# A graph and mixture-of-experts kernel: routing stages with all row gathers first, then all first scatters, then all second ones

### What does this kernel compute?

```python
# layer 0, graph step (of all edges only the first n are used)
xt = matmul(layernorm(x), weight).reshape(-1, heads, out_ch)
alpha = softmax(leaky_relu(alpha_l[row] + alpha_r[col], 0.01), axis=1)
x = x + broadcast(einsum('nh,nhd->nd', alpha[:n], xt[col[:n]]))
# layer 0, expert step: 6 experts, top 2 of a two-layer router
expert_logits = softmax(relu(f @ router_w1 + router_b1) @ router_w2 + router_b2)
top_w, top_i = top_k(expert_logits, 2)
x = x + sum(softmax(top_w) * three_layer_expert(f)[top_i])
# layer 1: graph attention over all edges, then 8 experts, top 2 of one gate product
gate_logits = layernorm(x) @ Wg + bg
top_w, top_i = top_k(gate_logits, 2)
x = x + sum(softmax(top_w) * two_layer_expert(layernorm(x))[top_i])
```

### Which lines change?

In a1 the gathered rows and scores of all 49 tiles get a buffer each, with one semaphore for each trip, so no gather waits for a buffer. In both routing stages GpSimd's order becomes: all gathers (a1 alone), the first scatters of all trips, the second scatters of all trips. The semaphore of the first scatters is now one for each trip. The token columns are rewritten by seven `move` calls behind VectorE's last trip and ahead of `tables`, which fills the tables of the expert stage. In a1 VectorE's loop over trips 1 to 3 is unrolled; in the other stages it stays a loop.

```diff
--- before.py
+++ after.py
@@ -398,8 +398,8 @@
             rhT = sb("rhT", [P, BODY, P])
             pR = [pb(f"pR{n}", [P, 512]) for n in range(2)]
         if pre == "attn0":
-            rows = sb("rows", [P, BODY, DIM + 4])
-            left = sb("left", [P, BODY, 4])
+            rows = sb("rows", [P, TILES, DIM + 4])
+            left = sb("left", [P, TILES, 4])
             z = sb("z", [P, BODY, 4])
             z1 = sb("z1", [P, BODY, 1])
             mix = sb("mix", [P, BODY, DIM])
@@ -411,7 +411,7 @@
 
         w_in = sem("w_in")
         w_ready = sem("w_ready")
-        gathered = [sem(f"gathered{j}", software=True) for j in range(BODY)] if pre == "attn0" else None
+        gathered = [sem(f"gathered{i}", software=True) for i in range(TRIPS)] if pre == "attn0" else None
         rows_in = sem("rows_in")
         rows_used = sem("rows_used")
         rstd_ready = sem("rstd_ready")
@@ -440,7 +440,7 @@
         ranks = sem("ranks")
         slots_ready = sem("slots_ready")
         moved = sem("moved")
-        sent = [sem(f"sent{k}", software=True) for k in range(2)] if routed else None
+        sent = [sem(f"sent{i}", software=True) for i in range(TRIPS + 1)] if routed else None
         count_in = sem("count_in")
         pad_made = sem("pad_made")
         ends_ready = sem("ends_ready")
@@ -597,11 +597,10 @@
 
                     for j in range(BODY):
                         t = i * BODY + j
-                        freed(gp, rows_used, max(0, t - BODY + 1))
-                        gp.indirect_dma_start(rows[:, j, :], None, K.T0,
-                                              bass.IndirectOffsetOnAxis(ap=K.dstI[:, t:t + 1], axis=0)).then_inc(gathered[j], 16)
-                        gp.indirect_dma_start(left[:, j, :], None, K.AL,
-                                              bass.IndirectOffsetOnAxis(ap=K.srcI[:, t:t + 1], axis=0)).then_inc(gathered[j], 16)
+                        gp.indirect_dma_start(rows[:, t, :], None, K.T0,
+                                              bass.IndirectOffsetOnAxis(ap=K.dstI[:, t:t + 1], axis=0)).then_inc(gathered[i], 16)
+                        gp.indirect_dma_start(left[:, t, :], None, K.AL,
+                                              bass.IndirectOffsetOnAxis(ap=K.srcI[:, t:t + 1], axis=0)).then_inc(gathered[i], 16)
 
                 def scatter(i, k):
 
@@ -611,7 +610,7 @@
                         gp.wait_ge(moved, i + 1)
                     for t in range(i * BODY, (i + 1) * BODY):
                         gp.indirect_dma_start(K.XS, bass.IndirectOffsetOnAxis(ap=K.POS[:, t, k:k + 1], axis=0),
-                                              Y[:, t, :], None).then_inc(sent[k], 16)
+                                              Y[:, t, :], None).then_inc(sent[i if k == 0 else TRIPS], 16)
 
                 if pre == "load":
 
@@ -628,17 +627,14 @@
                     gp.dma_start(K.X[0:TAIL, TILES - 1, :], x[full:NODES, :]).then_inc(x_in, 16)
                     edges.turn(gp)
 
-                late = 2 if pre == "attn0" else 0
-                for i in range(TRIPS + late + 1):
-                    if pre == "attn0" and i < TRIPS:
+                if pre == "attn0":
+                    for i in range(TRIPS):
                         gather(i)
-                    if routed and 0 <= i - late < TRIPS:
-                        scatter(i - late, 0)
-                    if routed and 0 <= i - late - 1 < TRIPS:
-                        scatter(i - late - 1, 1)
                 if routed:
                     for k in range(2):
-                        gp.wait_ge(sent[k], 16 * TILES)
+                        for i in range(TRIPS):
+                            scatter(i, k)
+                    gp.wait_ge(sent[TRIPS], 16 * TILES)
 
             @block.vector
             def _(v):
@@ -674,9 +670,8 @@
                         v.wait_ge(x_in, i * 16 + (32 if isinstance(i, int) and i == TRIPS - 1 else 16))
                         v.sem_inc(passed, 1)
                     if pre == "attn0":
-                        for j in range(BODY):
-                            v.wait_ge(gathered[j], i * 32 + 32)
-                        ch.link(nc.vector.tensor_tensor(z[:, :, :], left[:, :, :], rows[:, :, DIM:DIM + 4], ALU.add))
+                        v.wait_ge(gathered[i], 32 * BODY)
+                        ch.link(nc.vector.tensor_tensor(z[:, :, :], left[:, tiles(t0, BODY), :], rows[:, tiles(t0, BODY), DIM:DIM + 4], ALU.add))
                         ch.link(nc.vector.scalar_tensor_tensor(z[:, :, :], z[:, :, :], 0.01, z[:, :, :], ALU.mult, ALU.max))
                         ch.link(nc.vector.tensor_reduce(z1[:, :, :], z[:, :, :], AX.X, ALU.max))
                         nc.vector.tensor_tensor(z[:, :, :], z[:, :, :], z1[:, :, :].to_broadcast([P, BODY, 4]),
@@ -688,7 +683,7 @@
                         for j in range(BODY):
                             ch.mark(nc.vector.tensor_tensor(
                                 mix[:, j, :].rearrange("p (h c) -> p h c", h=HEADS),
-                                rows[:, j, 0:DIM].rearrange("p (h c) -> p h c", h=HEADS),
+                                rows[:, tiles(t0 + j, 1), 0:DIM].rearrange("p o (h c) -> p (o h) c", h=HEADS),
                                 z[:, j, :].rearrange("p (h o) -> p h o", o=1).to_broadcast([P, HEADS, CH]), ALU.mult))
                         ch.settle()
                         for j in range(BODY):
@@ -791,13 +786,11 @@
                     ch.settle()
                     ch.link(V.tensor_tensor(pos[:, :, :], pos[:, :, :], K.dump[:, tiles(t0, BODY), :], ALU.add))
                     assert ch.n == placing, ch.n
-                    if not isinstance(i, int) or i > 0:
-                        move(i - 1, t0 - BODY)
                     V.tensor_copy(K.POS[:, tiles(t0, BODY), :], pos[:, :, :]).then_inc(slots_ready, 1)
 
                 def move(i, t0):
 
-                    v.wait_ge(sent[0], i * (16 * BODY) + 16 * BODY)
+                    v.wait_ge(sent[i], 16 * BODY)
                     nc.vector.tensor_scalar(Y[:, tiles(t0, BODY), DIM:DIM + 1].rearrange("p t o -> p (t o)"), token[:, tiles(t0, BODY)],
                                             float(NODEROWS), None, ALU.add).then_inc(moved, 1)
 
@@ -817,16 +810,21 @@
                 trip(0)
                 if pre == "load":
                     edges.spans(v)
-                with v.Fori(1, TRIPS - 3) as i:
-                    trip(i)
+                if pre == "attn0":
+                    for i in range(1, TRIPS - 3):
+                        trip(i)
+                else:
+                    with v.Fori(1, TRIPS - 3) as i:
+                        trip(i)
                 trip(TRIPS - 3)
                 trip(TRIPS - 2)
                 trip(TRIPS - 1)
                 if pre == "load":
                     edges.table(v)
                 if routed:
+                    for i in range(TRIPS):
+                        move(i, i * BODY)
                     tables(Chain(v, place_chain, TRIPS * placing))
-                    move(TRIPS - 1, (TRIPS - 1) * BODY)
 
             @block.scalar
             def _(act):
```

### What does the profiler show before the change?

How to read it: one execution, slowest core, us unless ns; L and a number is a source line. 1 busy time by engine, 2 the same in 40 slices (tenths; PEclk the granted TensorE clock), 3 DMA queues, 4 the chain that set the end, 5 groups by cost and what they waited for, 6 DMA issues and landing times. The chain is left out here.

```text
span 3003.7 us, 51618 instructions
## 1 busy us (share of the span) xinstructions
PE 2099.2 (70%) x12494; PEld 1844.5 (61%) x12495; DVE 1611.4 (54%) x4211; ACT 826.5 (28%) x2262; POOL 1441.2 (48%) x1457
## 2 busy tenths in 40 slices
PE   2533329898475787878778878766069898898970
PEld 2433227777354666666666666656068898888970
DVE  6365613222473555555555555557156655766545
ACT  1333302222141111111111111113044554545530
POOL 1267633333105777777777777746523322323220
PEclk8756569999796888888888888875589999999985
DMA  6212242222343444444444444422421221312207
GB/s 150 80 49 78 78 118 93 92 94 91 103 169 93 114 111 114 113 114 112 113 113 111 112 114 113 113 60 90 114 66 65 72 72 35 101 35 72 72 28 256
DMA packets 245332, 292.27 MB, mean 97 GB/s; under 512 B 102061, under 2 KB 199492, under 8 KB 245180
## 3 DMA queue, kind: packets, MB, share of 16 engines
q0 software_dynamic: 66224, 181.07, 20.9%
q1 hardware_dynamic: 165526, 97.08, 11.9%
q10 hardware_dynamic: 13544, 13.73, 1.4%
HBM read 213.94 MB, written 78.22 MB: 97 GB/s over the span
## 5 line engine op out<-in xcount | busy, mean ns | idle before, releaser
L1449 POOL DMA_INDIRECT at_G<-h_as,at_idx x850 | 809.5, 952 | 268.5 <-issue 255.2
L1600 PE MATMUL at_pAgg<-at_G,at_OH 128*128 128x260 f32 x1700 | 536.5, 480 | 164.3 <-DVE at_ACC L1498 94.5
L1600 PEld LDWEIGHTS at_pAgg<-at_G,at_OH 128*128 128x128 f32 x1700 | 399.1, 242 | 265.5 <-DVE at_G L1480 186.5
L1063 POOL DMA_INDIRECT expert_out<-e_ob,e_to x212 | 205.7, 970 | 742.8 <-DVE e_ob L1294 710.5
L1480 DVE TENSOR_TENSOR at_G<-at_G,at_pIds 128x1536 f32<-128x1536 f32 x150 | 249.8, 1665 | 147.9 <-ACT at_pIds L1565 147.9
L1267 DVE TENSOR_TENSOR e_hT_low<-e_full,e_hT_high 128x256 fp32r<-128x256 f32 x432 | 228.0, 535 | 155.5 <-ACT e_hT_high L1214 154.9
L1137 PE MATMUL e_pH<-e_xT_high,e_WA_high 128*128 128x256 f32 x864 | 256.9, 297 | 73.0 <-DVE e_xT_low L1229 65.8
L1558 ACT ACTIVATE at_OT<-at_pTr 128x384 f32<-128x384 f32 (+1 forms) x300 | 125.8, 470 | 649.6 <-PE at_pTr L1585 642.0
L1213 ACT ACTIVATE e_full<-e_pH,e_BA 128x256 f32<-128x256 f32 x432 | 218.8, 507 | 205.8 <-PE e_pH L1139 137.9
L1138 PE MATMUL e_pH<-e_xT_low,e_WA_high 128*128 128x256 f32 x864 | 249.3, 288 | 0.0
L1139 PE MATMUL e_pH<-e_xT_high,e_WA_low 128*128 128x256 f32 x864 | 249.0, 288 | 0.0
(11 more groups left out here) (294 smaller groups left out, 3685.9 us busy)
## 6 DMA issues: line engine op xcount, KB each, us to landing
e_xs<-slot_rows SPq DMA_DIRECT2D x106, 257.0 KB
at_G<-h_as,at_idx POOLq DMA_INDIRECT x850, 2.8
b_rows<-expert_out SPq DMA_DIRECT2D x14, 896.0 KB
f_rows<-expert_out ACTq DMA_DIRECT2D x14, 896.0 KB, 7.5
e_rawA<-in_L_ffn_W_dram SPq DMA_DIRECT2D x8, 1024.0 KB, 5.1
e_rawL<-in_L_ffn_W_dram SPq DMA_DIRECT2D x8, 1024.0 KB
xt_ar<-a_og SPq DMA_DIRECT2D x7, 910.0 KB, 4.4
h_as<-b_og SPq DMA_DIRECT2D x7, 910.0 KB, 4.3
```

Of the source, the lines that this page charges most:

```text
L1063: gp.indirect_dma_start(K.YS, bass.IndirectOffsetOnAxis(ap=to[b][:, s:s + 1], axis=0), ob[b][:, s, :], None).then_inc(sent[b], 16)
L1449: gp.indirect_dma_start(G[j][:, c, :], None, K.T1, bass.IndirectOffsetOnAxis(ap=idx[j][:, c:c + 1], axis=0)).then_inc(gathered[j], 16)
L1600: last = nc.tensor.matmul(pAgg[:, 0:DIM + 4], OH[j][:, c, :], G[j][:, c, :], start=(j == 0 and c == 0), stop=(j == NJ - 1 and c == CHUNKS[ ...
```

### How fast was the old version?

| | us |
|---|---|
| median of 3 runs | 3004.27 (3001.69 to 3007.28) |
| profiled execution, its own time | 3005.34 |
| its span in the profile | 3003.7 |
| GpSimd (POOL) busy, whole span | 1441.2 |
| VectorE (DVE) busy, whole span | 1611.4 |

### Faster or slower?

Slower: a run takes 0.74% more time than it did.

The changed kernel takes 3026.98 us in the median (9 runs, 3020.74 to 3031.74), beside 3004.51 us (10 runs) of the kernel before on the same chip: a ratio of 1.0074 with a 95% interval of 1.0063 to 1.0085, so 22 us slower (19 to 26). Forecast were 3014 us, 10 us slower, with a range from 3005 to 3020. The direction was right; the forecast size is less than half of what came.

What follows compares the result with a forecast made beforehand. GpSimd's issue of indirect transfers was taken to bound both routing stages, each ending with its last scatter. The first stage's -2 us and the second's +11.7 gave +10 on 3004.3: 3014 us, range 3005 to 3020.

Steps and rivals of the forecast that it cites:

- GpSimd's cost of a transfer stays, and the stage ends with its last scatter: Both routing stages: GpSimd issues every indirect transfer, one costing 0.97 us (0.96 in the second) plus a 0.30 us gap.
- The second stage loses 11.7 us, since it has no gathers to bring forward: Second routing stage: its second scatters move to the end, so it ends at 2174.8 us against 2163.1.
- The 2 us that the forecast added: Second routing stage: TensorE's outputs move up only partly, so VectorE's last slots come at 2103.8 us, not 2101.8.
- In the first stage VectorE loses all its gather waits but the first, 41.5 us, and its last slots come as much earlier: First routing stage: gather waits fall by 60.3 - 18.8 = 41.5 us, moving VectorE's last slots from 374.5 to 333.0 us.
- 0.5 was taken for the missing rewrites and the unrolled loop: First routing stage, VectorE: removed rewrites and the unrolled loop may bring the last slots another 0.5 us earlier.
- the forecast 332.5: First routing stage: time in us of VectorE's last slots, from which 9.0 us of first scatters and 62.7 of second follow.
- 404.2: First routing stage: forecast end in us, 332.5 + 9.0 + 62.7, against 406.2 before the change.
- The first stage gains 2 us: First routing stage: ends at 404.2 us against 406.2, as the 41.5 us won on VectorE are paid back in a tail.
- The strongest way to the other side: First routing stage: GpSimd issues 196 transfers back to back, 249 us instead of 279; kernel 2986 us; chance of faster 0.07.

### Why the prediction had the direction right and the size wrong

The main cause of the slowdown is the order of GpSimd's scatters. With all 49 second scatters of a routing stage behind all first ones, GpSimd idles while VectorE prepares slots, and then has 62 us of second scatters left when the last slots are there. The rewrites of the token column, which now all stand behind VectorE's last trip, belong to this order. A kernel that kept all gathers first, but sent the second scatters of each trip behind the first ones of the next in both stages, with the rewrites placed to suit, took 26 us less than the kernel before, where the changed one took 22 more (ratios 0.9916 and 1.0074). Of these 48 us between the two, 34 go with the first stage's order alone (3007.7 to 2973.3 us, the second stage as before in both).

- **GpSimd's cost of a transfer stays, and the stage ends with its last scatter: right.** A scatter takes 0.97 us (0.96 in the second stage) plus a gap of 0.30 before and after the change; GpSimd's busy time in the first stage is 190.3 and 190.4 us, and what follows the stages kept its length within 2.2 us.
- **The second stage loses 11.7 us, since it has no gathers to bring forward: right, 12.9 measured.** With the change in this stage alone the kernel was 13 us slower (ratio 1.0043, 1.0028 to 1.0057). A trip there has 7 first scatters, 7 x 1.26 = 8.8 us, while the slots of a trip come every 12 to 13 us (9.6 for the last). The 4 us between used to be filled with second scatters. The 2 us that the forecast added because TensorE's outputs of the last trip cannot come so early stood for a wait that measured 3.9 us. The last slots still came 71.9 us into the stage, against 71.3 in the forecast, since VectorE won more elsewhere: that this number fits so well is in part luck.
- **In the first stage VectorE loses all its gather waits but the first, 41.5 us, and its last slots come as much earlier: right for those waits, wrong for the slots. This is the step that failed.** The gather waits went from 60.3 to 19.9 us. The step took VectorE's wait for ScalarE's exponential of the scores as fixed, without a reason. ScalarE runs its queue in order, and the exponential of the next trip's scores stands behind six tiles of the present one; as soon as VectorE came early, it waited there: 12.9 us in all instead of 2.2. The rest of VectorE's way became about 3.7 us shorter, where 0.5 was taken for the missing rewrites and the unrolled loop; no run parts those two. So the last slots came at 341.1 us, 33.4 earlier, and not at the forecast 332.5. Behind them lie 7 first and 49 second scatters at the same 1.28 us as before, so the 8.6 us passed into the end: 412.7 against 404.2.
- **The first stage gains 2 us: wrong by that term, it lost 6.4.** What GpSimd still had to issue behind the last slots grew from 31.7 to 71.6 us, more than the 33.4 us that VectorE won. With ScalarE's exponential issued two tiles earlier in the changed kernel and nothing else altered, VectorE's wait was 3.6 us, the last slots stood at 331.8 and the stage took 275.4 us from first gather to last scatter start, against 278.4 before the change. That is close to the forecast of this stage, and it measures the term: the kernel went from a ratio of 1.0074 to 1.0043, 9 us.
- **The strongest way to the other side, GpSimd issuing the first stage's 196 transfers back to back in 249 us because VectorE runs far ahead: not what this order gives, but what its gathers allow.** In the changed order the last trip's slots would be needed when the first 42 of the first scatters are out, at about 304 us (250.7 + 42 x 1.28, an estimate); they came at 341.1. With the second scatters placed behind the first ones of the next trip the stage took 250.2 us, though VectorE was no faster (last slots at 342.1). So a faster VectorE was not needed for it; another order of the scatters was.

The Trainium skill, in "PSUM — Partial Sum Buffer", section "Engine vs sequencer instructions", says that the queues of ScalarE, VectorE and GpSimd are strictly first in, first out. The trace agrees: the exponential whose input was ready at 220.3 us started at 221.78, directly behind an activation that began at 221.53 and belongs to the trip before.

What stays open: the stretches of the two profiled executions differ by 6.4 + 12.9 - 2.2 + 0.4 = 17.5 us, the timed runs by 22 (19 to 26). These two executions themselves took 3022.86 and 3005.34 us, 17.5 apart, the first near the low end of the changed kernel's runs. With the first stage alone changed the kernel was 9 us slower, with the second alone 13. No run tells whether the other few us are more than the spread of executions.

### What carries over to other kernels?

When one engine issues everything and another prepares its work, look at what is left to issue when the last work is ready: here, moving ready work behind work that still waited saved nothing and left a tail. Bringing independent work (here the gathers) forward, and keeping the ready second halves between the first ones, gave 250.2 us where the same 196 transfers had taken 279.4. And when a wait of an engine goes away, ask which in-order queue it will reach too early: the wait that was hidden behind the old one, here ScalarE's, has to be put into the sum.

### What did the runs show of the hardware that was not expected?

Nothing of the chip differed from the rows of before: the scatters took 0.96 to 0.97 us each in the median in every order, even 49 in a row, and the longest time to landing was 11.2 us in the changed kernel (11.4 before), with a median of 2.8. One thing stands in the rows that is easy to miss: in the kernel before, a gather of 1040 bytes for each of 128 rows (`a_rows`) took GpSimd 955 ns on average and one of 16 bytes (`a_left`) 953. So in this stage the number of indirect transfers set GpSimd's time, not their bytes.

The Trainium skill, in "Perfetto Trace Analysis", section "DMA Instruction — SWDGE (GPSIMD)", says that the profiled end of such an instruction is the end of writing its descriptors and not that of the movement. The trace agrees: 0.97 us of instruction beside a median of 2.8 us to landing.
